# Audio tower block: second input and gate weights moved ahead, own order for the last batch, b1 ahead of the expert rows, no filler products on TensorE

## The edit

The second input gets a place of its own (the last rows of `resid`, which are not yet in use) and a semaphore of its own, and is loaded without waiting for the transposes of the first, ahead of all constants but the first two. The product of the two gate weights, and its copy, move from the start of the third round into the second. The round that has only `b` and `c` gets an order of its own on TensorE, ScalarE, VectorE and GpSimd. The transpose of b1 moves ahead of the waits for the expert table and `w2`. All `keep_clock` calls go.

```diff
 def x_of(b):                     # new
+    return resid[:, NT - XT:NT, :] if isinstance(b, int) and b == 1 else x_rows[:, :, :]
 # SyncE
-            def load_x(b):
-                if begun(b - 1):
+            def load_x(b, p):
+                if begun(b - 1) and not (isinstance(b, int) and b == 1):
                     sp.wait_ge(xT_ps.sem, xT_ps.count(b - 1))
...
             for dst, src in consts_w:
+            load_x(1, 1)
             for dst, src in consts_p:
             for dst, src in consts_a:
-            load_x(1)
             for dst, src in consts_d:
 # GpSimd, round with only b and c
+                    inverse_std(c, 2, ...); inverse_std(c, 3, ...); decay_q(b); decay_k(b); scatter(c)
 # ScalarE
                 if first(b):
-                    gate_weights()
+                if x_ is None and a_ is None and b is not None:
+                    keep_xnT(b, 0); keep_xnT(b, 1); keep_q(b, 0); keep_v(b, 0); norm_o(c); keep_q(b, 1)
+                    keep_k(b, 0); keep_v(b, 1); keep_v(b, 2); keep_k(b, 1); norm_x2(c); keep_k_tok(b)
+                    keep_x2T(c, 0); keep_x2T(c, 1); keep_gate(b, 0); keep_gate(b, 1)
+                    return
...
                 if first(a_):
                     decay_tables()
+                    gate_weights()
 # VectorE, round with only b and c
+                    stats_o(c); scale_o(c); add_resid(c); stats_r(c); decay_chunk(b, 0); repeat_x2(c)
+                    decay_chunk(b, 1); keep_state(b, 0); choose(c); keep_state(b, 1); place(c)
+                    decay_chunk(b, 2); apply_gate(b, 0); apply_gate(b, 1); apply_gate(b, 2)
 # TensorE
                 if first(b):
-                    pe.wait_ge(in_b.sem, in_b.count(0))
-                    gate_weights()                       # it ended with the wait for wg_sb
-                do(x_, transpose_x, 0)
+                if x_ is None and a_ is None and b is not None:
+                    output(c, 0); transpose_xn(b, 0); transpose_xn(b, 1); output(c, 1)
+                    queries(b, 0); values(b, 0); queries(b, 1); keys(b, 0); values(b, 1); values(b, 2)
+                    keys(b, 1); score(b, 0); transpose_x2(c, 0); transpose_x2(c, 1); transpose_k(b)
+                    score(b, 1); router(c); chunk_state(b, 0); gates(b, 0); chunk_state(b, 1); rank(c)
+                    attend(b, 0); score(b, 2); attend(b, 1); gates(b, 1); attend(b, 2)
+                    return
+                do(x_, transpose_x, 0, p)
                 do(c, output, 0)
                 if first(b):
-                    keep_clock(18)
+                    pe.wait_ge(wg_sb.sem, wg_sb.count(0))
...
                 if first(a_):
                     pe.wait_ge(in_p.sem, in_p.count(0))
-                    keep_clock(22)
                 do(a_, pointwise, 0, 1 - p)
...
-                if c is not None and b is None:
-                    keep_clock(30)
                 do(c, transpose_x2, 0)
...
                 do(a_, dft_cosine)
+                if first(a_):
+                    pe.wait_ge(in_b.sem, in_b.count(0))
+                    gate_weights()
                 do(b, keys, 1)
                 do(b, score, 0)
-                if c is not None and b is None:
-                    keep_clock(5)
                 do(c, rank)
 # TensorE, hand-over to the experts
-            keep_clock(72)
+            pe.wait_ge(b1_in.sem, b1_in.count(0))
+            tr(ps[6][:, 0:E * FC], b1_rows[:, :], ident[0:E * FC, 0:E * FC]).then_inc(b1_ps.sem, 1)
             pe.wait_ge(table_sb.sem, table_sb.count(0))
             pe.wait_ge(w2_in.sem, w2_in.count(0))
-            pe.wait_ge(b1_in.sem, b1_in.count(0))
-            tr(ps[6][:, 0:E * FC], b1_rows[:, :], ident[0:E * FC, 0:E * FC]).then_inc(b1_ps.sem, 1)
             pe.wait_ge(b1_sb.sem, b1_sb.count(0))
```

More of the change, by code:

```diff
@@ L259, in build @@
         empty_in = event("empty_in", 16)
-        x_in = event("x_in", 16)
+        x_in = [event(f"x_in{p}", 16) for p in range(2)]
         zeroed = event("zeroed")
@@ L440, in tiles, with x_of @@
                 run(j, j % 2, j // 2)
+        def x_of(b):
+            return resid[:, NT - XT:NT, :] if isinstance(b, int) and b == 1 else x_rows[:, :, :]
         def full(t):
@@ L478, in _ @@
         def _(sp):
-            def load_x(b):
-                if begun(b - 1):
+            def load_x(b, p):
+                if begun(b - 1) and not (isinstance(b, int) and b == 1):
                     sp.wait_ge(xT_ps.sem, xT_ps.count(b - 1))
-                sp.dma_start(x_rows[:, :, :], a["x"][ds(b, 1)].rearrange("o (t p) d -> p (o t) d", p=CH)
-                             ).then_inc(x_in.sem, 16)
-            load_x(0)
+                sp.dma_start(x_of(b), a["x"][ds(b, 1)].rearrange("o (t p) d -> p (o t) d", p=CH)
+                             ).then_inc(x_in[p].sem, 16)
+            load_x(0, 0)
             for dst, src in consts_w:
                 sp.dma_start(full(dst), src).then_inc(in_w.sem, 16)
+            load_x(1, 1)
             for dst, src in consts_p:
@@ L501, in run @@
                 if x_ is not None and not (isinstance(x_, int) and x_ < 2):
-                    load_x(x_)
+                    load_x(x_, p)
                 if c is not None:
@@ L615, in run @@
                     pool.wait_ge(tables.sem, 1)
+                if x_ is None and a_ is None and b is not None:
+                    inverse_std(c, 2, cvar_sb, crstd_sb, 0)
+                    inverse_std(c, 3, cvar_sb, crstd_sb, 1)
+                    decay_q(b)
+                    decay_k(b)
+                    scatter(c)
+                    return
                 do(c, inverse_std, 2, cvar_sb, crstd_sb, 0)
@@ L822, in run @@
                 if first(b):
-                    gate_weights()
                     act.wait_ge(zeroed.sem, 3)
                     act.wait_ge(head_of_sb.sem, head_of_sb.count(0))
+                if x_ is None and a_ is None and b is not None:
+                    keep_xnT(b, 0)
+                    keep_xnT(b, 1)
+                    keep_q(b, 0)
+                    keep_v(b, 0)
+                    norm_o(c)
+                    keep_q(b, 1)
+                    keep_k(b, 0)
+                    keep_v(b, 1)
+                    keep_v(b, 2)
+                    keep_k(b, 1)
+                    norm_x2(c)
+                    keep_k_tok(b)
+                    keep_x2T(c, 0)
+                    keep_x2T(c, 1)
+                    keep_gate(b, 0)
+                    keep_gate(b, 1)
+                    return
                 do(x_, keep_xT, 0, 0, p)
@@ L1148, in run @@
                     dve.wait_ge(zeroed.sem, 3)
+                if x_ is None and a_ is None and b is not None:
+                    stats_o(c)
+                    scale_o(c)
+                    add_resid(c)
+                    stats_r(c)
+                    decay_chunk(b, 0)
+                    repeat_x2(c)
+                    decay_chunk(b, 1)
+                    keep_state(b, 0)
+                    choose(c)
+                    keep_state(b, 1)
+                    place(c)
+                    decay_chunk(b, 2)
+                    apply_gate(b, 0)
+                    apply_gate(b, 1)
+                    apply_gate(b, 2)
+                    return
                 do(a_, tap, 1, 4, 1 - p)
@@ L1284, in gate_weights, with transpose_x @@
                 last.then_inc(wg_ps.sem, 1)
[L1285 to L1293, removed]
+            def transpose_x(b, half, p):
                 if half == 0:
-                    pe.wait_ge(x_in.sem, x_in.count(b))
+                    pe.wait_ge(x_in[p].sem, (b - p) * 8 + 16)
                 for u in range(2):
@@ L1301, in transpose_x @@
                         last = tr(bank("A", "xT", g)[0:HD, CH * t:CH * (t + 1)],
-                                  x_rows[:, XT // 2 * u + t, HD * half:HD * (half + 1)], ident[0:CH, 0:CH])
+                                  x_of(b)[:, XT // 2 * u + t, HD * half:HD * (half + 1)], ident[0:CH, 0:CH])
                     last.then_inc(xT_ps.sem, 1)
@@ L1504, in run @@
                     pe.wait_ge(in_c.sem, in_c.count(0))
-                if first(b):
-                    pe.wait_ge(in_b.sem, in_b.count(0))
-                    gate_weights()
-                do(x_, transpose_x, 0)
+                if x_ is None and a_ is None and b is not None:
+                    output(c, 0)
+                    transpose_xn(b, 0)
+                    transpose_xn(b, 1)
+                    output(c, 1)
+                    queries(b, 0)
+                    values(b, 0)
+                    queries(b, 1)
+                    keys(b, 0)
+                    values(b, 1)
+                    values(b, 2)
+                    keys(b, 1)
+                    score(b, 0)
+                    transpose_x2(c, 0)
+                    transpose_x2(c, 1)
+                    transpose_k(b)
+                    score(b, 1)
+                    router(c)
+                    chunk_state(b, 0)
+                    gates(b, 0)
```

(13 more changed lines are left out.)

## What the kernel has to compute

```python
h = conv_depthwise(x, 7 taps) ; h = relu(h @ w_pw + b_pw) ; h = maxpool2(h)      # 750 -> 375 positions
y = real(fft2(h)) ; h = layernorm(y) * gamma + beta                              # token mixer
n = layernorm(h)
q, k, v = silu(n @ Wq), silu(n @ Wk), silu(n @ Wv)                               # 12 heads of 16
o = (q k^T * decay) v * sigmoid(n @ Wg1 @ Wg2)
h = h + layernorm(o @ Wo) * ln_w + ln_b                                          # decaying linear attention
n = layernorm(h) ; gates = top2(n @ Wg + bg)                                     # 8 experts
h = h + sum_e gates_e * (relu(n @ W1_e + b1_e) @ W2_e + b2_e)                    # mixture of experts
```

## The kernel as it stood

| | before |
|---|---|
| median of 3 runs | 717.1 us (713.23 to 717.58) |
| the profiled execution | 715.59 us, span 713.7 us |
| TensorE busy | 622.6 us (87%) |
| TensorE weight load busy | 513.6 us (72%) |
| VectorE busy | 378.8 us (53%) |
| ScalarE busy | 287.0 us (40%) |
| GpSimd busy | 256.0 us (36%) |
| filler products of `keep_clock` (L1291) | 294 records, 40.0 us |
| mean granted TensorE clock | 0.93 of full speed |

### Its profile

One profiled execution on the slowest core, in us unless ns is written; L12 is line 12 of the kernel. 1 busy time (PEld: TensorE's weight loads), 2 busy tenths in 40 slices (PEclk: granted clock), 3 DMA queues, 4 the chain that ended last, 5 costly groups with the idle time before them and its releaser, 6 DMA issues.

```text
span 713.7 us, 15478 instructions
## 1 busy us (share of the span) xinstructions
PE 622.6 (87%) x4625; PEld 513.6 (72%) x4626; DVE 378.8 (53%) x1259; ACT 287.0 (40%) x691; POOL 256.0 (36%) x336
## 2 busy tenths in 40 slices
PE   1574989998998999899889788999999999999991
PEld 1454757667675776767566687999999999999981
DVE  3446478787877877873724440443344434444340
ACT  2153527163352725416150101544554445544440
POOL 2002134443637435362622330233333333333331
PEclk9996999999998999989875969999999999999996
DMA  4400162101111011010100682233332233323324
GB/s 129 120 21 0 34 263 64 47 27 45 45 49 45 23 39 30 16 44 18 45 17 23 171 210 70 36 52 52 49 47 47 51 52 51 45 46 52 52 30 140
DMA packets 38013, 42.79 MB, mean 60 GB/s; under 512 B 8877, under 2 KB 34789, under 8 KB 37804
## 3 DMA queue, kind: packets, MB, share of 16 engines
q1 hardware_dynamic: 23100, 25.23, 12.5%
q0 software_dynamic: 14160, 16.53, 12.3%
q10 hardware_dynamic: 720, 0.60, 0.3%
HBM read 27.17 MB, written 17.42 MB: 62 GB/s over the span
## 4 chain that ended last, share of the span: by engine, by line
PE 71%; DVE 8%; POOL 6%; issue 5%; DMA 4%; ACT 4%; POOLq 0%; ACTq 0%; DVEq 0%
PE ps L1597 15%; PE ps L1580 10%; PE ps L1585 6%; PE ps L1382 6%; PE ps L1408 5%; PE ps L1445 5%; PE ps L1291 5%; PE ps L1341 4%; DMA x_area<-in_x 3%; POOL rstd L576 3%; PE ps L1313 2%; PE ps L1613 2%; PE ps L1479 2%; DVE area L1003 2%; DVE stats L939 2%
## 5 line engine op out<-in xcount | busy, mean ns | idle before, releaser
L1597 PE MATMUL ps<-w,wide 128*128 x648 | 116.7, 330 | 4.0 <-issue 1.9
L881 ACT ACTIVATE area<-store 128x1158 f32 x54 | 63.1, 1170 | 123.0 <-DVE wide L1253 122.3
L1597 PEld LDWEIGHTS ps<-w,wide 128*128 128x128 f32 x648 | 103.9, 190 | 9.8 <-issue 9.7
L637 POOL DMA_INDIRECT total<-wide,dest x54 | 84.2, 1560 | 25.1 <-issue 13.4
L1580 PE MATMUL ps<-wide,area 128*128 128x128 f32 x648 | 82.6, 278 | 2.7 <-ACT wide L888 2.7
L1580 PEld LDWEIGHTS ps<-wide,area 128*128 128x128 f32 x648 | 80.5, 194 | 3.0 <-ACT area L881 2.9
L573 POOL TENSOR_TENSOR minus<-fill,mv 125x3 f32<-125x3 f32 x32 | 12.3, 384 | 188.7 <-DVE mv L944 188.5
L1270 DVE SCALAR_TENSOR_TENSOR wide<-ps,gate_of,x_area 128x192 f32<-128x192 f32 x54 | 22.6, 418 | 103.1 <-PE ps L1597 103.1
L362 POOL TENSOR_TENSOR idle<-idle 1x1 f32<-1x1 f32 x62 | 11.3, 183 | 166.3 <-DVE wide L1270 149.1
L1253 DVE TENSOR_SCALAR wide<-ps,area 128x128 f32<-128x128 f32 x162 | 46.9, 345 | 44.6 <-issue 35.4
L602 POOL DMA_INDIRECT routed<-x,slots x48 | 59.4, 1237 | 17.4 <-issue 17.4
(11 more groups left out here) (165 smaller groups left out, 1127.8 us busy)
## 6 DMA issues: line engine op xcount, KB each, us to landing
x_area<-routed SPq DMA_DIRECT2D x54, 129.5 KB
w<-in_w POOLq DMA_DIRECT2D x1, 4608.0 KB, 15.2
x_area<-in_x SPq DMA_DIRECT2D x8, 562.5 KB
store<-in_w SPq DMA_DIRECT2D x8, 384.0 KB, 5.2
total<-resid SPq DMA_DIRECT2D x8, 281.2 KB
out_rows<-total SPq DMA_DIRECT2D x1, 2250.0 KB, 9.1
store<-in_w SPq DMA_DIRECT2D x16, 96.0 KB, 5.4
total<-wide,dest POOLq DMA_INDIRECT x54, 3.5
```

The source lines that it names most:

```text
L637: nc.gpsimd.indirect_dma_start(total, bass.IndirectOffsetOnAxis(ap=dest[p][:, 0:1], axis=0), yo[p][:, :], None, compute_op=ALU.add).then_i ...
L881: nc.scalar.activation(w1[p], store[:, ds(e, 1), :].rearrange("p o w -> p (o w)"), ACT.Copy).then_inc(w1_sb.sem, 1)
L1597: last = mm(ps[6 + p][:, 0:D], hid[p][:, m, :], w2[:, ds(e, 1), m, :].rearrange("p o d -> p (o d)"), start=(m == 0), stop=(m == FC - 1))
```

## On the chip

Change in run time: -3.4%.

| | before | after |
|---|---|---|
| median | 716.9 us (713.23 to 717.58, 4 runs) | 690.9 us (687.27 to 693.34, 4 runs) |
| ratio after to before | | 0.9658, 95% interval 0.9604 to 0.9712 |
| the profiled execution | 715.59 us, span 713.7 us | 693.34 us, span 691.5 us |
| TensorE busy | 622.6 us | 584.8 us |
| mean granted TensorE clock | 0.93 | 0.922 |

What follows compares the result with a forecast made beforehand. The prediction took a chain of waits to bound the kernel, with TensorE working in order. Gains of 11 + 5 + 3.5 = 19.5 us off 717.1 gave 697.5 us, range 688 to 707.

Steps and rivals of the forecast that it cites:

- start: Up to the first DFT product of batch 1: early second input, no filler, no gate-weights wait; 11 us gained.
- last batch: Last batch of attention: scores come several microseconds earlier, with transposes and router behind them; 5 us net gained.
- hand-over: From batches to experts: b1 done early, first expert product near 438 instead of 442.9; 3.5 us gained after colder-clock charge.
- the middle: The eight-batch middle keeps its work, so nothing gained or lost there.
- The second gain: Start: second set of filler products goes and transposes beside it stop waiting for gate weights; 5 us before restart charge.
- The charge for a colder clock: Start: TensorE restarts after idle time at the lower clock level; 3 us given back at each of two restarts.
- The first gain: Start: with early input and no filler, first pointwise products begin near 24 instead of 36; 12 us.
- the colder clock, 1 to 2 us: Hand-over: expert products start at a colder clock without filler; 1 or 2 us off the 5 us gain.
- The strongest way to a slower kernel: Start and last batch: TensorE without filler stays at half clock, some 25 us given back, 723 us; slower by over 1%: 0.03.

Runs made afterwards that it cites:

- repeated profile of the changed kernel: The changed kernel run and profiled once more with no edit; 689.71 us, ratio 0.9667 to the kernel before.

## Review

### Why the prediction was right, and which terms it mis-sized

Forecast was a faster kernel, 697.5 us with 688 to 707 as the range, from three gains of 11 (start), 5 (last batch) and 3.5 us (hand-over). Measured were 690.9 us against 716.9, 26 us in place of 19.5: the direction and the range held, and all three terms were mis-sized. Misses in both directions offset each other. In the profiled pair the start and the hand-over gave 5.7 us more than forecast, the last batch and the final round behind it 4.7 us less, and the middle, which was to give nothing, gave 3.1.

**The main cause of the outcome is the start.** TensorE works its list in order, and in the kernel before it stood behind the second input, which landed at 26.6, behind filler, and behind a wait for the gate weights' copy, while the data for its next useful products lay ready. Up to the first DFT product of batch 1 the kernel before took 80.85 us and the changed one 65.79 (65.53 in a second profile), 15.1 us of the 26. With the load of the second input alone put back late, that point came at 73.18 and the whole took a ratio of 0.9737 to the kernel before, against 0.9658: about half of the start's gain is the early load. With all 147 filler products put back into the changed kernel and nothing else, the point came at 64.10, sooner still, and the whole ratio was 0.9597. So the filler cost time before because of its place on TensorE's list, between late data and ready work; with the order mended it runs almost wholly in idle time. The gate weights' product kept its new place in every run, so its own share of the start is not shown.

**The start's size, forecast as 11 us, was 15.1.** Two of its terms failed. The second gain was set at 5 us, the length of the filler, and the transposes beside the filler, which had stood behind the gate weights' wait as well, were named and given nothing. The normalised rows had lain ready for 6.8 us before TensorE took them and lay 0.1 us in the changed kernel, so this gain was 6.7. The charge for a colder clock was 3 us for each of the two restarts, 6 in all, and came to 4.3 in this profile and 3.9 in the second. The first pointwise products took 7.07 us in place of 5.21 with filler ahead (1.9 us), and after the second restart a lead of 17.45 us at its first transposes (52.40 in place of 69.85) had shrunk to 15.06 at the DFT (2.4 us). The first gain, forecast as 12 us, was 12.6.

**The last batch, forecast as 5 us, has two values.** With the own order the stretch between the two batches' output products took 39.7 us in one profile of the changed kernel and 28.2 in the next; before it took 40.4. The work on VectorE was the same to 0.1 us, the mean granted clock 0.70 and 1.00. The forecast took the lower clock of the kernel before as given and priced the waits alone, at 5 us. That is the step that failed. TensorE's idle time in the stretch was 4.8 us before (and again 4.8 with the general order put back alone), 3.9 and 3.1 us in the two profiles of the changed kernel, so the waits taken out came to 1 to 1.8 us. Where the clock stayed up, 12.2 us were gained, and 10.5 of them are TensorE's busy time for the same products, 25.1 us in place of 35.6. Of the 12.2 us, 3.4 were lost again in the final round, because GpSimd was still scattering batch 6 when the statistics of batch 7 were ready, 3.1 us too long. Net 8.8 us in one execution and 0.3 in the other.

Whether the new order makes the fall of the clock rarer is open. The clock was low in two of six profiles with the new order (39.7 us at 0.70 and 34.2 us at 0.80) and in both with the general one, of which none shows the stretch at full clock. Filling the short waits with products gave 28.3 us, as did three profiles without them (28.2 to 28.3). The whole times lean towards the new order: with the general order put back alone the ratio was 0.9724 (0.9669 to 0.9779), against 0.9597 to 0.9667 in the five measurements with the new order and the early input. The intervals overlap in three of the five, and the kernels of the other two differed in one more thing.

**The hand-over, forecast as 3.5 us, was 5.1 to 5.4.** The mechanism was the one told: the filler ended 13 us after the expert table was ready, and b1 and ScalarE's weight copies stood behind it. The first expert product came 17.9 us after the counts in place of 23.0. The failed term is again the colder clock, 1 to 2 us: the expert tiles took 256.2 us against 256.0, and their first twelve products 2.77 us against 2.90, slow both times. With b1 put back behind the waits, but no filler, the hand-over took 17.8 us; with b1 ahead and the 72 filler products kept, hand-over and tiles together took 275.0 us, against 279.0 before and 273.9 to 274.1 changed. Taking out the filler alone is worth all of it, moving b1 alone 4 of the 5 us.

**The strongest way to a slower kernel did not come.** It had TensorE stay at half clock through the start and the last batch. At the start the clock was soon back: the DFT's first twelve products behind the first restart took 2.19 us as before, and the queries' first four behind the second 1.43 us as before. In the last batch the clock was low in one profile of two, but it had been low there before as well, at the same mean of 0.70, so nothing was given back.

**The middle was said to gain or lose nothing.** Between the first DFT of batch 1 and the output products of batch 6 it took 277.3 us before, and 274.2 and 278.3 us in the two profiles of the changed kernel. The mean granted clock there was 0.94, 0.96 and 0.94 and TensorE's busy time 256.6, 252.0 and 257.0 us for the same products, so it is the clock's spread between executions, and it is larger than the hand-over's error.

### What to carry to other kernels

Before pricing filler by its length, look at what lies ready behind it on the in-order engine: filler in a true wait cost nothing that could be measured here, while filler that stood behind late data and ahead of ready work held the work up. A term that rests on a stretch at the lower clock level needs two sizes, one for each level, and more than one profile; here one 40 us stretch differed by 11.5 us between executions of one program. When a stage is made shorter, check which helper engine is still at work for the stage before: GpSimd's scatter took a quarter of the gain back.

### What the runs showed of the hardware

The clock's lower level was held through dense work. In the first profile of the changed kernel TensorE was busy 18.39 of 19 us from 357 to 376, with router, score, attention and gate products, at a granted clock of 0.50 throughout. In the kernel before, with filler of 128 by 128 products on TensorE from 420.4, the clock was low for the first 4 us and rose in the next; busy time by stretch:

```profile
420.50:424.50 4.00, 4.00 (x20) 4.00 (x20) 3.60 (x12) 0.00 (x0) 3.19 (x3) 0.50 0.51 148
424.50:428.50 4.00, 4.00 (x34) 4.00 (x33) 1.23 (x6) 0.00 (x0) 3.08 (x4) 0.89 0.84 196
```

The Trainium skill, page "TensorE: Matmul & The Clock Gate", section "What's actually happening", says that the default state is throttled and that activity releases it. The filler rows agree; in the 19 us at 0.50 TensorE was busy for 97% of the time and the clock did not rise.

The return did not need filler. In the repeated profile of the changed kernel the clock fell in the attention of the batch before, and rose again within 8 us under the kernel's own products:

```profile
332.00:336.00 4.00, 4.00 (x33) 2.65 (x31) 3.51 (x6) 0.00 (x0) 3.39 (x3) 0.50 0.19 46
336.00:340.00 4.00, 3.96 (x47) 2.55 (x45) 2.04 (x13) 0.48 (x1) 3.39 (x3) 0.99 0.28 73
```

What decides between the two cases is not shown.

The granted clock of the first 28 us can't be taken at its word. The changed kernel's row, busy time by stretch, gives 1.00,

```profile
0.00:28.00 28.00, 10.57 (x33) 6.29 (x35) 13.28 (x15) 8.56 (x16) 3.95 (x18) 1.00 0.38 129
```

and so does the same stretch of the kernel before. But in that kernel twelve transposes took 2.95 us at 9 us, and six of the same kind took 0.80 us at 70:

```profile
9.08 2.95 PE L1301 MATMUL ps<-ident,x_area 125*96 125x125 f32 x12 [9.08 <-DMA x_area<-in_x]
...
70.17 0.80 PE L1301 MATMUL ps<-ident,x_area 125*96 125x125 f32 x6
```

The durations tell the level there, not the clock's row. The Trainium skill, page "TensorE: Matmul & The Clock Gate", section "Seeing it yourself", warns that the clock events in a trace have been observed to be unreliable, and this case agrees for the time up to the first fall.
